# Value fields of the given phase stored by ScalarE's queue, some turnings of the solve as transposes, token rows in four buffers from two queues

**Profile.** The page is one execution under the profiler, slowest core; times in us unless marked ns, Lnnn a source line. Parts: engine busy times, 40 slices in busy tenths (PEclk is TensorE's granted clock), DMA queues, the critical chain, the costliest instruction groups (busy, mean ns, idle before and its releaser), DMA issues. The chain is left out here.

```text
span 7765.8 us, 203822 instructions
## 1 busy us (share of the span) xinstructions
PE 5823.1 (75%) x88298; PEld 3997.2 (51%) x88298; DVE 4759.2 (61%) x10371; ACT 2861.9 (37%) x5138; POOL 58.2 (1%) x100
## 2 busy tenths in 40 slices
PE   3657777776578886357668588888888888888798
PEld 3236655665568885244224244444445444444476
DVE  4873232231897886655888666666666666666643
ACT  1433322322000001214663355444545445455444
POOL 0000000000000000000000000000000000000000
PEclk9775555555789897668779799999999999999899
DMA  0221111111111000100000000000000000000000
GB/s 26 94 86 36 45 35 39 46 29 41 58 38 38 15 16 8 55 16 2 1 3 2 9 2 2 2 2 2 2 2 2 2 2 2 2 2 2 11 1 9
DMA packets 136245, 152.77 MB, mean 20 GB/s; under 512 B 31079, under 2 KB 116255, under 8 KB 135199
## 3 DMA queue, kind: packets, MB, share of 16 engines
q1 hardware_dynamic: 133968, 137.44, 6.3%
q10 hardware_dynamic: 1359, 1.95, 0.1%
HBM read 77.05 MB, written 62.50 MB: 18 GB/s over the span
## 5 line engine op out<-in xcount | busy, mean ns | idle before, releaser
L2742 PE MATMUL ps<-pal_onehot,pal_gram 128*92 128x465 f32 (+1 forms) x1536 | 783.8, 593 | 81.1 <-DVE pal_onehot L3154 80.7
L2910 ACT ACTIVATE pal_rext<-ps 92x465 f32<-92x465 f32 (+1 forms) x768 | 424.5, 553 | 705.6 <-PE ps L2742 705.6
L3154 DVE TENSOR_SCALAR pal_onehot<-ps,pal_key_sb 92x465 f32<-92x465 f32 (+1 forms) x768 | 520.6, 690 | 235.1 <-PE ps L2734 234.5
L2762 PE MATMUL ps<-pal_rel,pal_w_sb 128*128 128x450 f32 (+1 forms) x768 | 445.7, 665 | 186.9 <-DVE pal_rel L3102 186.9
L2752 PEld LDWEIGHTS ps<-pal_onehot,pal_rext 128*51 128x51 f32 x15872 | 442.4, 137 | 227.5 <-issue 101.6
L2752 PE MATMUL ps<-pal_onehot,pal_rext 128*51 128x45 f32 x15872 | 483.4, 227 | 59.6 <-ACT pal_rext L2910 37.3
L862 DVE TENSOR_TENSOR fs_share<-ps,fs_mask 128x384 f32<-128x384 f32 x64 | 30.1, 534 | 704.9 <-PE ps L651 704.9
L1074 PE MATMUL ps<-fr_terms,ident 123*123 123x192 f32 x2304 | 433.3, 352 | 0.0
L1078 PE MATMUL ps<-fr_terms,ident 123*123 123x192 f32 (+1 forms) x1560 | 336.3, 376 | 123.2 <-DVE fr_terms L1194 122.9
L1074 PEld LDWEIGHTS ps<-fr_terms,ident 123*123 123x123 f32 x2304 | 426.7, 206 | 0.0
L2920 ACT ACTIVATE pal_act<-ps,pal_b1s 128x450 f32<-128x450 f32 (+1 forms) x384 | 249.0, 648 | 481.1 <-PE ps L2762 479.1
(11 more groups left out here) (485 smaller groups left out, 11832.1 us busy)
## 6 DMA issues: line engine op xcount, KB each, us to landing
fw_fields<-fw_made SPq DMA_DIRECT2D x64, 460.0 KB
fs_xq<-fw_fields SPq DMA_DIRECT2D x32, 368.0 KB, 5.3
fr_z<-fw_z SPq DMA_DIRECT2D x32, 184.5 KB
fr_state<-fw_r SPq DMA_DIRECT2D x16, 369.0 KB
fs_xr<-fw_fields SPq DMA_DIRECT2D x32, 184.0 KB, 5.1
fs_xv<-fw_fields SPq DMA_DIRECT2D x32, 184.0 KB, 3.8
fs_xw<-fw_fields SPq DMA_DIRECT2D x32, 184.0 KB, 3.1
fw_r<-fs_r SPq DMA_DIRECT2D x64, 92.0 KB, 2.7
```

The source lines that it names most:

```text
L2742: nc.tensor.matmul(ps[0:T, GATHER_AT[j % 2]:GATHER_AT[j % 2] + (u1 - u0) * KM], gram[:, :], onehot[:, h, u0 * KM:u1 * KM], start=True, sto ...
L2762: nc.tensor.matmul(ps[:, HIDDEN_AT[s % 2]:HIDDEN_AT[s % 2] + wide], w1[:, :], rel[:, s % 2, 0:wide], start=True, stop=True).then_inc(hidde ...
L2910: nc.scalar.activation(rext[0:T, h, u0:u1, 0:KM], ps[0:T, GATHER_AT[j % 2]:GATHER_AT[j % 2] + (u1 - u0) * KM].rearrange("t (s k) -> t s k" ...
L3154: nc.vector.tensor_scalar(onehot[0:T, h, u0 * KM:u1 * KM], ps[0:T, SPREAD_AT[j % 2]:SPREAD_AT[j % 2] + (u1 - u0) * KM], key[:, 0:1], None, ...
```

**Timings so far.**

| what | value |
|---|---|
| time, median of 3 | 7759.69 us (7758.46 to 7765.02) |
| profiled execution | 7767.54 us, span 7765.8 us |
| PE busy | 5823.1 us (75%) |
| DVE busy | 4759.2 us (61%) |
| ACT busy | 2861.9 us (37%) |
| tokens, TensorE's first matmul to the last | 5.6 to 75.6 us |
| given phase, first to last store issued | 185.7 to 507.9 us |
| solve, turnings of L662 and L681 | 537.1 to 1791.5 us |

**Computes.**

```python
o = layer_norm(x, ln_g, ln_b)
qkv = jnp.einsum('sbd,ed->sbe', o, slow_W).reshape(slen, bsz, H, 5 * DH + 2)
q, k, v, rk, rv, beta, rbeta = jnp.split(qkv, ..., axis=-1)
beta, rbeta = jax.nn.sigmoid(beta), jax.nn.sigmoid(rbeta)
q, k = sum_norm(elu_p1(q)), sum_norm(elu_p1(k))
rk = jax.nn.softmax(rk, axis=-1)
def ff_step(W, inp):
    qt, kt, vt, bt = inp
    v_old = jnp.einsum('bhij,bhj->bhi', W, kt)
    W = W + (bt * (vt - v_old))[..., :, None] * kt[..., None, :]
    return (W, jnp.einsum('bhij,bhj->bhi', W, qt))
...
def rec_step(carry, inp):
    q_rec = jax.nn.softmax(h, axis=-1)
    R = R + (bt * (vt - v_old))[..., :, None] * kt[..., None, :]
    h = zt + jnp.einsum('bhij,bhj->bhi', R, q_rec)
```

**Patch.** In `tokens` the row buffer has four slots. SyncE's queue loads the even groups and ScalarE's queue the odd ones. The loops are unrolled, and TensorE no longer waits for its own matmuls before it releases a slot. In `fw_given` the store of five fields becomes a store of the first three from SyncE's queue and one of the two value fields from ScalarE's queue. In `fw_solve` half of the turnings of L662 (side 0) and a quarter of those of L681 (side 0, first half) are issued as `transpose` instead of `matmul` against the identity.

```diff
--- before.py
+++ after.py
@@ -115,17 +115,19 @@
 def tokens(nc, m, c):
 
     with Layer(nc) as ctx:
-        rows = ctx.enter_context(nc.sbuf_tensor("tok_rows", [128, 2, G * ROWS], F32))
+        rows = ctx.enter_context(nc.sbuf_tensor("tok_rows", [128, 4, G * ROWS], F32))
         w = ctx.enter_context(nc.sbuf_tensor("tok_w_sb", [128, 2 * D], F32))
         b = ctx.enter_context(nc.sbuf_tensor("tok_b_sb", [ROWS_PE, D], F32))
         weights = ctx.enter_context(nc.semaphore("tok_weights"))
-        rows0 = ctx.enter_context(nc.semaphore("tok_rows0"))
-        rows1 = ctx.enter_context(nc.semaphore("tok_rows1"))
-        rows_free = ctx.enter_context(nc.semaphore("tok_rows_free"))
+        rows_loaded = [ctx.enter_context(nc.semaphore(f"tok_rows{k}")) for k in range(4)]
         done = ctx.enter_context(nc.semaphore("tok_done"))
         psum_free = ctx.enter_context(nc.semaphore("tok_psum_free"))
         block = ctx.block()
-        rows_loaded = [rows0, rows1]
+
+        def load(queue, n):
+            if n >= 4:
+                queue.wait_ge(done, n - 3)
+            queue.dma_start(rows[:, n % 4, :], c["tok_rows"][:, n * G * ROWS:(n + 1) * G * ROWS]).then_inc(rows_loaded[n % 4], 16)
 
         @block.sync
         def _(sp):
@@ -133,38 +135,33 @@
             sp.dma_start(b[:, :], c["tok_b"]).then_inc(weights, 16)
             sp.dma_start(m.ident[:, :], c["ident"]).then_inc(weights, 16)
             sp.dma_start(m.ones[:, :], c["ones"]).then_inc(weights, 16)
-            with sp.Fori(0, NG // 2) as i:
-                for u in range(2):
-
-                    sp.wait_ge(rows_free, i * 2 + u + 1)
-                    sp.dma_start(rows[:, u, :], c["tok_rows"][:, bass.ds((i * 2 + u) * (G * ROWS), G * ROWS)]).then_inc(rows_loaded[u], 16)
+            for n in range(0, NG, 2):
+                load(sp, n)
 
         @block.tensor
         def _(pe):
-            pe.sem_inc(rows_free, 2)
             pe.wait_ge(weights, 64)
-            with pe.Fori(0, NG // 2) as i:
-                for u in range(2):
-                    pe.wait_ge(rows_loaded[u], i * 16 + 16)
-                    pe.wait_ge(psum_free, i * 2 + u + 1)
-                    for q in range(G):
-                        out = m.ps[0:T, u * 512 + q * D:u * 512 + (q + 1) * D]
-                        at = q * ROWS
-                        nc.tensor.matmul(out, rows[:, u, at:at + T], w[:, 0:D], start=True, stop=False)
-                        nc.tensor.matmul(out, rows[:, u, at + 1:at + 1 + T], w[:, D:2 * D], start=False, stop=False)
-                        last = nc.tensor.matmul(out, m.ones[:, 0:T], b[:, :], start=False, stop=True)
-                    last.then_inc(done, 1)
-
-                    pe.wait_ge(done, i * 2 + u + 1)
-                    pe.sem_inc(rows_free, 1)
+            for n in range(NG):
+                pe.wait_ge(rows_loaded[n % 4], 16 * (n // 4 + 1))
+                if n >= 2:
+                    pe.wait_ge(psum_free, n - 1)
+                for q in range(G):
+                    out = m.ps[0:T, n % 2 * 512 + q * D:n % 2 * 512 + (q + 1) * D]
+                    at = q * ROWS
+                    nc.tensor.matmul(out, rows[:, n % 4, at:at + T], w[:, 0:D], start=True, stop=False)
+                    nc.tensor.matmul(out, rows[:, n % 4, at + 1:at + 1 + T], w[:, D:2 * D], start=False, stop=False)
+                    last = nc.tensor.matmul(out, m.ones[:, 0:T], b[:, :], start=False, stop=True)
+                last.then_inc(done, 1)
 
         @block.scalar
         def _(act):
-            act.sem_inc(psum_free, 2)
-            with act.Fori(0, NG // 2) as i:
-                for u in range(2):
-                    act.wait_ge(done, i * 2 + u + 1)
-                    nc.scalar.activation(m.h[:, bass.ds((i * 2 + u) * (G * D), G * D)], m.ps[0:T, u * 512:u * 512 + G * D], ACT.Copy).then_inc(psum_free, 1)
+            load(act, 1)
+            load(act, 3)
+            for n in range(NG):
+                act.wait_ge(done, n + 1)
+                nc.scalar.activation(m.h[:, n * G * D:(n + 1) * G * D], m.ps[0:T, n % 2 * 512:n % 2 * 512 + G * D], ACT.Copy).then_inc(psum_free, 1)
+                if n % 2 and n + 4 < NG:
+                    load(act, n + 4)
 
 
 def layer_norm(nc, m, src, dst, tag, gain=None, shift=None, early=None):
@@ -290,6 +287,8 @@
         def per_head(ap):
             return ap.rearrange("p (h j) -> p h j", j=DH)
 
+        fields = f.fields[:, :, 0:FW_CE].rearrange("f s (t e) -> s t f e", t=T)
+
         @block.sync
         def _(sp):
             sp.dma_start(w[:, :], c["fw_w"]).then_inc(weights, 16)
@@ -298,16 +297,14 @@
                 sp.dma_start(to, zeros[:, :]).then_inc(padded, 16)
             for k in range(2):
                 sp.dma_start(f.r[k, :, FW_CE:], zeros[0:DH, :]).then_inc(padded, 16)
-            fields = f.fields[:, :, 0:FW_CE].rearrange("f s (t e) -> s t f e", t=T)
             beta = f.beta.rearrange("s (t e) -> s t e", t=T)
             for s in range(B):
                 u = s % 2
                 sp.wait_ge(dve_made, s + 1)
-                sp.wait_ge(act_read, s + 1)
-                sp.dma_start(fields[s], made[:, u, :].rearrange("t (f e) -> t f e", f=FW_FIELDS)).then_inc(made_out[u], 16)
+                sp.dma_start(fields[s][:, 0:VWF, :], made[:, u, 0:VWF * 256].rearrange("t (f e) -> t f e", f=VWF)).then_inc(made_out[u], 16)
                 sp.dma_start(beta[s], made_beta[:, u, :]).then_inc(made_out[u], 16)
-            sp.wait_ge(out0, 32 * (B // 2))
-            sp.wait_ge(out1, 32 * (B // 2))
+            sp.wait_ge(out0, 48 * (B // 2))
+            sp.wait_ge(out1, 48 * (B // 2))
             sp.wait_ge(padded, 80)
 
         @block.gpsimd
@@ -368,8 +365,10 @@
                     act.wait_ge(dve_made, s - 1)
                 nc.scalar.activation(be[:, u, :], ps[0:T, at + BB:at + BB + 16], ACT.Exp, scale=-1.0).then_inc(be_ready, 1)
                 if s >= 2:
-                    act.wait_ge(made_out[u], 32 * (s // 2))
+                    act.wait_ge(made_out[u], 48 * (s // 2))
                 nc.scalar.activation(made[:, u, VWF * 256:], ps[0:T, at + VV:at + VV + 512], ACT.Copy).then_inc(act_read, 1)
+                act.wait_ge(act_read, s + 1)
+                nc.scalar.dma_start(fields[s][:, VWF:, :], made[:, u, VWF * 256:].rearrange("t (f e) -> t f e", f=2)).then_inc(made_out[u], 16)
 
             act.wait_ge(zeroed, 2)
             stage(0)
@@ -396,7 +395,7 @@
                 step(nc.vector.tensor_reduce(small[:, 1, :], per_head(qk[:, :]), X, ALU.add))
                 step(nc.vector.reciprocal(small[:, 2, :], small[:, 1, :]))
                 if s >= 2:
-                    dve.wait_ge(made_out[u], 32 * (s // 2))
+                    dve.wait_ge(made_out[u], 48 * (s // 2))
                 step(nc.vector.tensor_tensor(per_head(made[:, u, 0:512]), per_head(qk[:, :]), inner(small[:, 2, :], DH), ALU.mult))
                 dve.wait_ge(rke_ready, s + 1)
                 step(nc.vector.tensor_reduce(small[:, 3, 0:8], per_head(rk[:, u, :]), X, ALU.add))
@@ -659,7 +658,11 @@
                             t = k * FW_SUB + j
                             for h in FW_SIDES:
                                 r = rows(h, k // 2)
-                                ins = nc.tensor.matmul(ps[h * 64:h * 64 + FW_WC, at[k] + j * 32:at[k] + (j + 1) * 32], gs[r, b % 3, :, t], m.ident[r, r], start=True, stop=True)
+                                to = ps[h * 64:h * 64 + FW_WC, at[k] + j * 32:at[k] + (j + 1) * 32]
+                                if h == 0:
+                                    ins = nc.tensor.transpose(to, gs[r, b % 3, :, t], m.ident[r, r])
+                                else:
+                                    ins = nc.tensor.matmul(to, gs[r, b % 3, :, t], m.ident[r, r], start=True, stop=True)
                 ins.then_inc(pre_full, 4)
                 pe.wait_ge(beta_sorted, b + 1)
                 o = bank(n + GRAM + 4)
@@ -678,7 +681,11 @@
                         for h in FW_SIDES:
                             r = slice(h * 64, h * 64 + FW_WC)
                             for e in range(2):
-                                ins = nc.tensor.matmul(ps[rows(h, e), at + j * FW_WC:at + (j + 1) * FW_WC], tp[r, 32 * e + 8 * k + j, :], m.ident[r, r], start=True, stop=True)
+                                to = ps[rows(h, e), at + j * FW_WC:at + (j + 1) * FW_WC]
+                                if h == 0 and e == 0:
+                                    ins = nc.tensor.transpose(to, tp[r, 32 * e + 8 * k + j, :], m.ident[r, r])
+                                else:
+                                    ins = nc.tensor.matmul(to, tp[r, 32 * e + 8 * k + j, :], m.ident[r, r], start=True, stop=True)
                     ins.then_inc(pre_full, 1)
 
             def times(k, stage, given, parts):
```

**After the run.** Run time went up by 6.2%.

The kernel after takes 8243.44 us (median of 3, 8238.1 to 8254.3), 1.0624 of the time before (95% interval 1.06 to 1.0648): 484 us slower, where 57 us less were forecast. The page of its profiled execution begins so; PE is the busy share in 40 slices, PEclk the granted clock in tenths.

What follows compares the result with a forecast made beforehand. Three stages, each bound differently: tokens by TensorE's pace, the given phase's stores by about four full DMA engines, the solve by TensorE's instruction count. 7759.7 - 9 - 3 - 45 = 7703 us, range 7665 to 7765 us.

Steps and rivals of the forecast that it cites:

- The tokens: Tokens, 5.6 to 75.6 us: unrolled loops spare TensorE's idle time between groups and the table load, -9 us.
- The second store queue: Given phase: a second queue shares the same four full DMA engines, -3 us; if the single queue limits, -35 us.
- TensorE is paced by instruction count: Solve, L662 and L681: a matmul is two instructions, a transpose one, so transposes give -32 and -13 us.
- Nothing else ends later on this path: Solve: TensorE waits mostly for its own issue, so the full -45 us reach the sum.
- the rival: Solve: transposes can't run beside their neighbour tile, 100 ns for each of 1536, 154 us, about 7900 us; slower 0.14.

**Why the prediction was wrong.**

The main cause of the 484 us is that the transposes alternate with plain matmuls of the other side of the array, and every change from one to the other costs time. A turning is a small transposition on TensorE. The kernel turns the data of two sides by turns, side 0 in the lower and side 1 in the upper half of the array's columns, and the change made transposes of half of the first turnings and of a quarter of the second. A matmul starts 0.19 us after the transpose before it, and the next transpose 0.29 us after the start of that matmul (0.10 us of this between the matmul's own two instructions), so a pair of turnings takes 0.485 us where it took 0.12. With both transposes taken back, and the rest of the change in place, the kernel took 7753.85 us instead of 8243.44 us. With the same transposes of the first turnings in one block of 64 ahead of the matmuls, and the second turnings plain, it took 7743.21 us. It is the alternation that costs.

**The tokens: right.** The forecast was -9 us, from the idle time of TensorE between two groups. Its last matmuls start at 65.1 instead of 75.6 us, 10.5 us sooner. The kernel before with this part alone took 7747.76 us, 0.9977 of before (0.9968 to 0.9987), which is 10 to 25 us less. The 10.5 us lie at the edge of that, and what more it may be stays open.

**The second store queue: right that it gives next to nothing.** The forecast was -3 us, on the ground that about four of the sixteen DMA engines were full and a second queue would share them. No row gave the 3 us, and these runs can't show so little. With the value fields on ScalarE's queue the share (27 to 28%) and the 95 GB/s stayed, the last store was issued at 497.5 us with one queue and at 497.5 to 502.2 us with two, and VectorE's wait was 37.2 us with one and 37.5 to 42.6 us with two. The Trainium skill, "DMA: Bandwidth & Descriptors" (How many engines), says that a transfer uses the largest number up to 16 that divides its slowest dimension, and the lowest-numbered ones; for 92 rows that would be 4 for either queue. The traces don't tell the engines apart. The unchanged rate agrees with that, and so, about, does the flat share: four full engines of sixteen would be 25%.

**"TensorE is paced by instruction count": wrong.** This is the step that failed first. The prediction took 31 ns as a price for each instruction (128 us for 4096) and let a transpose save one of two, -45 us in all. But the tiles of the array, the parts that small matmuls occupy, work at once. Four tiles in turn, two of each side, had 20 ns from one start to the next (a mean), two tiles of one side 40 ns, and a single tile 75 to 80 ns: each tile took a new instruction about every 80 ns, and the 20 ns are a quarter of it. Plain matmuls with all of side 0 first and then all of side 1 (in the second turnings one tile after the other) showed this without a transpose: 10.4 us for the 256 instructions of the first turnings instead of 7.9, 15.3 us for the second instead of 6.8, and a kernel of 7929.35 us. So halving the instructions of side 0 leaves side 1's 128 at 5.4 us, and the 45 us were never to be had. With the transposes of a batch in one block, the first turnings went from 7.9 to 7.7 us (mean of 16 batches).

**"Nothing else ends later on this path": wrong.** The sum put the alternation at nothing. Only the rival, a transpose that can't run beside its neighbour tile, had the loss in it, and it was priced at 100 ns for each of 1536 transposes, or 154 us. Measured it is 490 us, or 319 ns each: 31 - 7.9 = 23.1 us for 64 in the first turnings of a batch (361 ns each) and 15.6 - 6.8 = 8.8 us for 32 in the second (about 280 ns each). The 100 ns were a guess. The rows allowed a better estimate: one such instruction lasts 262 ns by the trace, so a transpose and a matmul wholly one behind the other take at least 0.52 us instead of 0.12, 0.4 us more for each transpose. That is somewhat over what was measured. The kernel before also had a place, once in a batch, where the shape of the tile changes, between two plain matmuls:

```profile
716.37 0.45 PE L668 MATMUL ps<-ident,fs_xo 64*46 64x64 f32 x4 [0.64 <-ACT fs_gc L787]
...
716.75 2.98 PE L681 MATMUL ps<-ident,fs_tp 46*32 46x46 f32 x142
```

L668 gives 46 columns out and L681 gives 32. The last of the four instructions starts at 716.51 us, so L681 starts 0.24 us behind it, against 20 ns between starts inside the turnings, and it is so in each of the 15 batches where one follows the other. L681 also waits for an eviction there, so the row is a hint and no proof.

**What a change costs, and why.** A plain matmul over 65 columns in place of the transpose, in the same order, gave the same pattern (0.29 us and 0.35 us) and 8279.92 us. So it isn't the transpose mode as such. A single change away from the alternation costs alike. Each batch's first turning comes behind the plain matmuls of the step before it (L650 of the kernel after, 64 columns out), of which 63 instructions run without a pause:

```profile
786.90 1.27 PE L650 MATMUL ps<-fs_kt 32*64 32x64 f32 x63 [2.47 <-issue]
...
788.10 0.26 PE L663 MATMUL ps<-ident,fs_gs 32*46 32x32 f32 x1
```

From the start of L650 to that of the transpose it is 1.20 us, to the wide matmul also 1.20 us (800.12 to 801.32), and to a plain matmul of 46 columns 1.01 us (724.76 to 725.77): 0.19 us for one change. A batch of the first turnings has 128 changes, and 23.1 us by 128 is 0.18 us. Two readings fit all of this. Either the transpose takes both halves of the columns and so can't share them with its neighbour, or every change of the tile's shape is paid, whatever stands in the array. The Trainium skill, "TensorEngine Tiling (Array Packing)" (Gotcha 2: Feature Incompatibilities), says that column tiling excludes the transpose mode for FP32 input on TRN2. All inputs here are fp32, and the 0.485 us for each pair agree with a transpose that isn't tiled by columns. The same page (Key Properties) says that a change of the tiling mode drains TensorE, and the 0.19 us at a change agree with that, as do the 0.24 us between L668 and L681. The ends of matmuls are modelled in the trace and lie behind the next start (0.26 us against 0.19 us), so it doesn't show the array empty. No run separates the two readings: the wide matmul changes the tile's shape too, and it writes PSUM partition 64, which side 1 writes as well. That the alternation costs the time is shown, what in it holds TensorE is inferred.

**Clock and other causes.** The granted clock of TensorE was 0.53 from 537 to 1860 us in both kernels and 0.52 in the rest of the solve after, so the clock, close to the lower of its two levels (1.2 GHz) in both, plays no part. From the end of the solve on both kernels take the same time within 12 us.

**What to carry to other kernels.**

Before an instruction is replaced by a cheaper one among small tiles, ask which part of the array it occupies and what runs beside it. Dividing busy time by the number of instructions gives no price where tiles overlap: look how often one and the same tile gets an instruction (every 80 ns here, with 20 ns between the starts of any two), and cut the tile that paces, not its partner. Keep the tiles in turn. If transposes or matmuls over more than half of the columns are used among column tiles, put them in one block, and split a queue only after seeing that the engines behind it have room.

**What was unexpected of the hardware.**

- With transposes of 32 rows and 46 columns in turn with matmuls of the other side, at a granted clock of 0.53, a transpose started 0.29 us after the first instruction of the matmul (0.19 us after its last), and the matmul 0.19 us after the transpose; with a plain matmul of 65 columns in its place it was 0.29 and 0.35 us.
- 64 transposes in a row took 1.95 us, 30 ns each.
- Merely ordering the tiles one after the other instead of in turn, with the same instructions, cost 175 us (7929.35 against 7753.85 us).
